# Second FFN in the block form of the first: seven-product down-projections, LoRA merged through ScalarE and an accumulating DMA

## The diff under test

The second FFN gets the schedule of the first. After the up-products of chunks 0 to 3 a pass adds the down-projections of chunks 0 and 1 with all eight products; chunks 2 to 9 go through four down blocks of seven products; chunk 10 is a tail at the end, from which the outputs are stored. One set of functions (`steady`, `block`, `p1` to `p7`) now serves both FFNs. For the blocks from the third on, the LoRA's product is scaled and copied from PSUM to a new tile `delta` by ScalarE, and a DMA from GpSimd's queue adds `delta` to the raw weights; VectorE no longer does that addition, but still makes the four sums of the weights, and now also the sums T1 to T4 of the gated data. In the first FFN's last block some VectorE work is put in another order. `delta` shares its space with small tiles used earlier.

```diff
+BLOCKS = ([(0,) + b for b in [("u", 0), ("u", 1), ("u", 2), ("u", 3), ("u", 4), ("d", 0), ("d", 1),
+                              ("u", 5), ("u", 6), ("u", 7), ("u", 8), ("d", 2), ("d", 3), ("u", 9)]]
+          + [(1,) + b for b in [("u", 2), ("u", 3), ("u", 4), ("u", 5), ("u", 6), ("d", 0), ("d", 1),
+                                ("u", 7), ("u", 8), ("u", 9), ("u", 10), ("d", 2), ("d", 3)]])
+F2 = 14
+LAST, END = F2 - 1, len(BLOCKS) - 1
...
 # GpSimd
+            def merge_by_dma(q):
+                for p in (P_ONE[q], P_TWO[q]):
+                    pool.wait_ge(raw_in[SLOT[p]], raw_count(p))
+                pool.wait_ge(delta_out, merged_by_dma(q))
+                pool.dma_start(merge_region(q), delta[:], accum_op=ALU.add).then_inc(merged_in, 16)
...
 # ScalarE
+            def delta_hi(q):
+                n = merged_by_dma(q)
+                if n == 1:
+                    act.wait_ge(lora_ready, HALVES)
+                else:
+                    act.wait_ge(merged_in, 16 * (n - 1))
+                act.wait_ge(merge_done, MERGE["block", q] + 1)
+                nc.scalar.activation(delta[:], PS[:, 6:8, :].rearrange("p b n -> p (b n)"), ACT.Copy,
+                                     scale=SCALING).then_inc(delta_out, 1)
...
+            def steady(q):
+                s, c = chunk_of(q - 1)
+                up = is_up(q - 1)
+                odd = up and c % 2 == 1
+                if q < END:
+                    part1_hi(q + 1, p4_done, q)
+                copy_bc(q)
+                if F2 < q <= END - 2:
+                    delta_hi(q + 2)
                 if odd:
+                    t23_hi(s, c)
+                elif up and is_up(q):
+                    t1_hi(s, c)
+                copy_e(q)
...
 # VectorE
+            def steady(q):
...
+                if not up:
+                    x_out(q - 1, "c")
                 else:
+                    if q != F2 + 2:
+                        mul0(s, c)
                     if odd:
+                        t23_sums(s, c)
+                    elif c < TAIL[s]:
+                        t1_sum(s, c)
+                if q < END:
+                    sums(q + 1)
+                    part1_lo(q + 1)
                 if odd:
+                    t23_lo(s, c)
+                elif up and is_up(q):
+                    t1_lo(s, c)
+                add_b(q)
                 if odd:
+                    b2_lo(s, c)
+                    t4_sum(s, c)
+                add_d(q)
+                if q < END:
+                    part2_lo(q + 1)
                 if odd:
+                    t4_lo(s, c)
...
                 if is_up(q):
+                    mul1(s, number(q))
                 else:
                     x_out(q, "a")
                     x_out(q, "d")
...
                     x_out(q, "b")
...
+                if q == END:
+                    w_lo(P_END, tail_w(0))
+                    x_out(q, "c")
...
             def last(q):
                 x_out(q - 1, "c")
-                s2_lo(1)
-                s2_lo(2)
-                add_b1(q)
+                for k in range(3):
+                    s2_lo(k)
+                add_b(q)
                 s2_lo(3)
                 tail_lo(0)
+                add_d(q)
                 tail_lo(1)
-                add_d1(q)
...
 # TensorE
+            def block(q):
+                p6(q)
+                if F2 < q <= END - 2:
+                    merge_block(q + 2)
+                if q == END - 1:
+                    merge_piece(P_END, 10, slice(0, D), 6)
+                p5(q)
+                p2(q)
+                p7(q)
+                if q < END and q != LAST:
+                    p1(q + 1)
+                p3(q)
+                p4(q)
...
-            for n in range(12):
...
-                half_step(n, ready[n // 6])
-            fast_chunk(6, lambda: merge_up(8), (pass_added, 5), (pass_added, 6))
...
-            for j in range(5):
-                down(0, j, down2_done)
-            for n, (h, o, cols, bank) in enumerate(OUTPUTS[KC:]):
...
-                for j in range(5):
-                    mm = product(PB[bank][:, cols], full_w(j), g_of(6 + j, h)[:, :, cols], chunk(o), j == 0, j == 4)
+            for n in range(4):
+                if n == 1:
+                    merge_block(F2 + 3)
+                if n == 3:
+                    p1(F2 + 2)
+                half_step(n, ready[n // 2])
+            for q in range(F2 + 2, END + 1):
+                block(q)
+            pe.wait_ge(w_ready, P_END + 1)
...
+            for n, (h, o, cols, bank) in enumerate(OUTPUTS):
+                pe.wait_ge(*free[n])
+                pe.wait_ge(g_ready, G_SPLIT[1, 10, h])
+                product(PB[bank][:, cols], tail_w(0), tail_g(1, 10, h)[:, :, cols], chunk(o), True, True).then_inc(down2_done, 1)
```

More of the change, by code:

```diff
@@ L99 @@
 SLOT += [0, 1, 4, 5, 3, 2, 0, 1, 4, 5, 3]
[L100 to L110, removed]
+P_CLASSIC = len(SLOT)
+SLOT += [0, 1, 3, 2]
+for _q in range(F2, len(BLOCKS)):
+    if _q == F2 + 2:
+        P_PASS = len(SLOT)
+        SLOT += [4, 5]
+    P_ONE[_q], P_TWO[_q] = len(SLOT), len(SLOT) + 1
+    SLOT += ((0, 1), (3, 2))[_q % 2]
+P_END = len(SLOT)
+SLOT.append(3)
 PIECES = len(SLOT)
@@ L133 @@
 G_SUM, G_SPLIT = {}, {}
[L134 to L146, removed]
+_sums = _splits = 0
+for _s in range(2):
+    for _c in range(2 * _s):
+        _splits += 1
+        G_SPLIT[_s, _c] = _splits
+    for _c in range(2 * _s, TAIL[_s], 2):
+        for _k, _names in ((0, ("T1",)), (1, ("T2", "T3")), (1, ("T4",))):
+            _sums += 1
+            for _name in _names:
+                G_SUM[_s, _c + _k, _name] = _sums
+        for _k, _names in ((0, ("T1",)), (1, ("T2", "T3")), (1, ("B21", "B22")), (1, ("T4",))):
+            _splits += 1
+            for _name in _names:
+                G_SPLIT[_s, _c + _k, _name] = _splits
+    for _c in range(TAIL[_s], (C1, 11)[_s]):
+        for _h in range(2):
+            _splits += 1
+            G_SPLIT[_s, _c, _h] = _splits
+MERGE = {}
+for _what in ([("chunk", 0), ("chunk", 1)] + [("block", F2 + _k) for _k in range(3)] + [("piece", P_PASS), ("piece", P_PASS + 1)]
+              + [("block", _q) for _q in range(F2 + 3, END + 1)] + [("piece", P_END)]):
+    MERGE[_what] = len(MERGE)
+MERGED = {("chunk", 0): 1, ("chunk", 1): 2, ("block", F2): 3, ("block", F2 + 1): 4,
+          ("piece", P_PASS): 5, ("piece", P_PASS + 1): 6, ("piece", P_END): 7}
 BANK_A, BANK_B, BANK_C, BANK_E = ((2, 4), (0, 2)), ((3, 5), (1, 3)), (1, 5), (0, 4)
@@ L177, in build @@
         sb("arena", [P, 28 * SLOT_BYTES // 4])
+        delta = sb("delta", [P, 2 * N])
+        DELTA_AT = AT + 28 * SLOT_BYTES
         HT = nc.alloc_sbuf_tensor_at("HT", [P, 7, 2, 2, N], F32R, offset=HT_AT)
@@ L360, in a2_raw, with side, is_up, number @@
                     .rearrange("p (b k r) -> p k b r", k=KC, b=TILES))
-        def fast(s, c):
-            return c if s == 0 else len(BLOCKS) + c - CLASSIC[1]
         def unit(s, c):
             return C1 * s + c
[L370 to L384, removed]
+        def side(q):
+            return BLOCKS[q][0]
+        def is_up(q):
+            return BLOCKS[q][1] == "u"
+        def number(q):
+            return BLOCKS[q][2]
+        def chunk_of(q):
+            return side(q), number(q)
+        def outputs(q):
+            return 4 * side(q) + number(q) + 1
+        def second_down(q):
+            return not is_up(q) and not is_up(q - 1)
+        def w_set(q):
+            return (q + side(q)) % 2
         def sum_region(q):
@@ L388, in sum_region, with merge_region, merged_by_dma, a_free @@
             return raw_flat[:, a:a + 1024]
+        def merge_region(q):
+            a = 3072 * (q % 2)
+            return raw_flat[:, a:a + 1024]
+        def merged_by_dma(q):
+            return q - F2 - 1
+        def a_free(q):
+            return (silu[0], unit(*chunk_of(q)) + 1) if is_up(q) else (out_a, outputs(q))
+        def b_free(q):
+            return (silu[1], unit(*chunk_of(q)) + 1) if is_up(q) else (out_b, outputs(q))
+        def c_free(q):
+            return (g_mul[0], unit(*chunk_of(q)) + 1) if is_up(q) else (out_c, outputs(q))
@@ new lines, in e_wait, with bank_a, bank_b, bank_c @@
+        def e_wait(q):
+            return {0: (res_added, 1), F2: (silu[1], unit(1, 1) + 1), F2 + 2: (pass_added, 5)}.get(q) or (copied_e, q)
+        def bank_a(q):
+            return PB[BANK_A[side(q)][q % 2]]
+        def bank_b(q):
+            return PB[BANK_B[side(q)][q % 2]]
+        def bank_c(q):
+            return PB[BANK_C[side(q)]]
+        def bank_e(q):
+            return PB[BANK_E[side(q)]]
+        def g_op(s, c, op):
+            return G[:, 2 * op + (c // 2 + s) % 2]
+        def g_ops(s, c, op, step, part):
+            a = 2 * op + (c // 2 + s) % 2
+            return G[:, a:a + 2 * step + 1:2 * step, part, :]
@@ L390, in g_pair @@
         def g_pair(c, part):
-            i = place(c)[1]
-            return G[:, 2 * i:2 * i + 2, part, :]
```

(257 more changed lines are left out.)

835 lines of the change are left out of this document (259 added, 576 removed).

## The computation

```python
def _L0_ffn_ref(x, w1, w3, w2, lora_A1, lora_B1, lora_A3, lora_B3, lora_A2, lora_B2):
    DIM, HID, R = 512, 1376, 16
    SCALING = 32.0 / 16.0

    def _lora_linear(x, w, a, b):
        base = jnp.einsum('bsd,od->bso', x, w)
        low = jnp.einsum('bsr,or->bso', jnp.einsum('bsd,rd->bsr', x, a), b)
        return base + low * SCALING
    h1 = _lora_linear(x, w1, lora_A1, lora_B1)
    h3 = _lora_linear(x, w3, lora_A3, lora_B3)
    g = jax.nn.silu(h1) * h3
    return _lora_linear(g, w2, lora_A2, lora_B2)

x = x + _L0_attn_ref(_L0_cond_ref(...), ...)     # routed LoRA, Taylor orders, first FFN (1248 hidden)
x = x + _L0_ffn_ref(_L0_cond2_ref(...), ...)     # slot LoRA with bias, then the FFN above
```

## Where the time went without the edit

| what | value |
|---|---|
| time, median of 3 (lowest to highest) | 448.58 us (448.51 to 448.97) |
| the profiled execution: its time, its span | 448.42 us, 446.7 us |
| VectorE busy | 324.0 us (73%), 471 instructions |
| ScalarE busy | 212.2 us (48%), 324 instructions |
| GpSimd busy | 29.3 us (7%), 51 instructions |
| TensorE's share of the chain that ended last | 95% |
| granted TensorE clock, all slices | 9 of tenths (full) |
| bytes moved by DMA, mean rate | 40.44 MB, 91 GB/s |

### Its profile

How to read it: one execution, slowest core, us unless ns; L and a number is a source line. 1 busy time by engine, 2 the same in 40 slices (tenths; PEclk the granted TensorE clock), 3 DMA queues, 4 the chain that set the end, 5 groups by cost and what they waited for, 6 DMA issues and landing times.

```text
span 446.7 us, 5568 instructions
## 1 busy us (share of the span) xinstructions
PE 441.4 (99%) x2009; PEld 363.5 (81%) x2009; DVE 324.0 (73%) x471; ACT 212.2 (48%) x324; POOL 29.3 (7%) x51
## 2 busy tenths in 40 slices
PE   8999999999999999999989999999999999999997
PEld 6788888888888888888778888888888888888886
DVE  5756699667989688896899248989853568887631
ACT  6364452345757447564565527365541124654300
POOL 1004100000001100005200000000000000000000
PEclk9999999999999999999999999999999999999999
DMA  8406800044574655657340010222201122121022
GB/s 301 132 0 195 201 0 1 12 119 117 117 190 118 147 133 121 145 138 198 109 150 6 18 48 18 70 66 61 74 2 41 57 91 66 48 66 53 1 102 87
DMA packets 20299, 40.44 MB, mean 91 GB/s; under 512 B 2672, under 2 KB 4736, under 8 KB 20272
## 3 DMA queue, kind: packets, MB, share of 16 engines
q1 hardware_dynamic: 16992, 32.51, 22.6%
q0 software_dynamic: 3280, 7.58, 9.7%
HBM read 37.98 MB, written 2.10 MB: 90 GB/s over the span
## 4 chain that ended last, share of the span: by engine, by line
PE 95%; DVE 3%; DMA 1%; ACT 0%; issue 0%; ACTq 0%
PE PS L1697 16%; PE PS L1698 16%; PE PS L1699 16%; PE PS L1562 15%; PE PS L1563 15%; PE PS L1564 15%; PE PS L1874 1%; DVE WU L938 1%; DMA X<-in_x 1%; DVE X L1180 1%; PE PS L1576 0%; PE PS L1922 0%; PE PS L1932 0%; PE PS L1933 0%; DVE S L1249 0%; DVE G L938 0%
## 5 line engine op out<-in xcount | busy, mean ns | idle before, releaser
L1697 PE MATMUL PS<-HT,WU 128*128 128x512 f32 x266 | 103.9, 391 | 1.3 <-DVE T L1123 1.0
L1698 PE MATMUL PS<-HT,WU 128*128 128x512 f32 x266 | 103.6, 389 | 0.0
L1699 PE MATMUL PS<-HT,WU 128*128 128x512 f32 x266 | 103.6, 389 | 0.0
L503 ACT ACTIVATE WU<-raw 128x256 fp32r<-128x256 f32 (+2 forms) x55 | 49.0, 897 | 31.0 <-PE PS L1699 15.1
L1697 PEld LDWEIGHTS PS<-HT,WU 128*128 128x128 f32 x266 | 50.0, 188 | 12.7 <-DVE T L1123 1.4
L938 DVE TENSOR_TENSOR WU<-raw,WU 128x256 fp32r<-128x256 f32 (+2 forms) x56 | 56.5, 1014 | 5.1 <-ACT WU L503 5.0
L1699 PEld LDWEIGHTS PS<-HT,WU 128*128 128x128 f32 x266 | 49.9, 188 | 10.5
L503 ACT ACTIVATE PS<-PS 128x512 f32<-128x512 f32 x46 | 26.8, 582 | 66.0 <-PE PS L1699 59.0
L1698 PEld LDWEIGHTS PS<-HT,WU 128*128 128x128 f32 x266 | 50.0, 188 | 10.0
L938 DVE TENSOR_TENSOR G<-T,G 128x1024 fp32r<-128x1024 f32 (+2 forms) x46 | 43.9, 967 | 12.2 <-ACT G L503 11.6
L503 ACT ACTIVATE G<-T 128x1024 fp32r<-128x1024 f32 (+2 forms) x47 | 39.8, 856 | 22.0 <-DVE T L1054 6.8
(11 more groups left out here) (170 smaller groups left out, 713.1 us busy)
## 6 DMA issues: line engine op xcount, KB each, us to landing
raw<-in_pieces SPq DMA_DIRECT2D x73, 256.0 KB, 3.0
raw<-in_parts SPq DMA_DIRECT2D x14, 512.0 KB, 3.6
raw<-in_parts POOLq DMA_DIRECT2D x14, 384.0 KB, 5.0
X<-in_x SPq DMA_DIRECT2D x8, 256.0 KB, 4.9
raw<-in_pieces SPq DMA_DIRECT2D x14, 128.0 KB, 2.8
out_x<-X SPq DMA_DIRECT2D x7, 256.0 KB, 2.0
su_raw<-in_stk_up POOLq DMA_DIRECT2D x6, 192.0 KB, 2.6
T<-in_lora_b POOLq DMA_DIRECT2D x16, 32.0 KB, 2.5
```

Source lines behind the costliest of these rows:

```text
L503: return nc.scalar.activation(o, i, ACT.Copy)
L1697: pe.matmul(bank, w[:, 1, cols], hi, start=start and kc == 0, stop=False, skip_group_check=not start)
L1698: pe.matmul(bank, w[:, 0, cols], low, start=False, stop=False, skip_group_check=not start)
L1699: mm = pe.matmul(bank, w[:, 0, cols], hi, start=False, stop=kc == 1, skip_group_check=not start)
```

## Timing with the edit

Run time stayed within half a per cent, down by 0.44%.

The changed kernel takes 446.89 us (446.62 to 447.20), where the kernel before took 448.77 us in the same comparison: 1.9 us less, a ratio of 0.9956 with a 95% interval of 0.9945 to 0.9968.

What follows compares the result with a forecast made beforehand. The prediction took TensorE, busy 99% of the span, to bound the kernel. Its terms summed as 448.6 - 5.3 - 0.7 + 2.5 + 0.6 = 445.7 us, between 442.8 and 449.0.

Steps and rivals of the forecast that it cites:

- 24 matmuls less: Second FFN's four down blocks: 168 matmuls of 512 columns in place of 192, at 0.22 us each, 5.3 us less.
- first FFN's last block, addition ahead of a split: First FFN's last block: an addition moved ahead of a weight split removes most of a 1.0 us wait, 0.7 us less.
- waits inside the second FFN's blocks: Four blocks after odd up-chunks: VectorE's last split and an addition come late by 0.5 to 0.8 us each, 2.5 us more.
- from the last matmul's start to the end: End of the kernel: output additions bunched behind a tail of 24 matmuls cost another 0.6 us.
- The strongest rival: One-buffer `delta` loop: with a 9 us landing, ten blocks stall, about 453 us; slower by over 0.2% had chance 0.15.

## Looking back

### Why the prediction was right, and where its terms were off

The main cause of the measured 1.9 us is that the second FFN's down-projections need 24 matmuls less, on an engine that is busy 98% of the span. Doing 24 matmuls again in the down blocks, with all else kept, put the time at 452.65 us, 5.8 us above the changed kernel; in the traces, starts aligned, that is 5.4 us, which is 24 times the 0.227 us between starts. With the 0.8 us gained in the first FFN that makes 6.2 us; 4.2 us of them were lost again, 3.4 us to waits for VectorE and 0.8 us to a burst of outputs at the end.

The terms, each as forecast and as the traces show it (us):

| term | forecast | measured |
|---|---|---|
| 24 matmuls less | -5.3 | -5.4 |
| first FFN's last block, addition ahead of a split | -0.7 | -0.8 (2.08 to 1.31) |
| waits inside the second FFN's blocks | +2.5 | +1.5 (0.10 to 1.57) |
| wait ahead of the tail for chunk 10 | none | +1.9 |
| from the last matmul's start to the end | +0.6 | +0.8 (2.87 to 3.68) |
| sum | -2.9 | -2.0 |

The two profiled spans differ by 1.68 us (446.73 to 445.05), and by 1.93 us with their starts aligned, so the sum closes within 0.1 us. Two errors of the forecast have opposite signs: the waits inside the blocks were put 1.0 us too high, and the 1.9 us ahead of the tail were left out. That the total came within 1.2 us of the forecast is in part luck.

- The matmuls were costed rightly, because the price was taken from the distance between starts and not from the 0.39 us that one lasts.

- The first FFN's last block gained 0.8 us where 0.7 had been put on one wait. By the traces alone, that wait, on the addition that was moved ahead of a weight split, became 0.6 us shorter; two others in the block became 0.5 us shorter together, and 0.36 us came new just behind it. The agreement of the totals is luck in part, and no run undoes this part of the change by itself.

- Some blocks were expected to wait for VectorE, since after an odd chunk it has more to do than the block lasts, first ahead of the seventh product and then at the last split. That is what happened: in such a block VectorE was busy 10.09 of 10.2 us, the addition ended at 393.92 us and its product started 0.25 us late, the split ended at 395.58 us and the next block started 0.16 us late, each with 0.11 us more at the following matmul. With the large split cut to a third, the waits inside the blocks fell from 1.57 to 0.80 us and vanished from three of the four such blocks.

- The size of that term was too large: 0.5 to 0.8 us had been put on each of four blocks, and they lost 0.19, 0.18, 0.65 and 0.11 us. The other 0.44 us of the 1.57 came in another block, from VectorE's order behind a wait for ScalarE. VectorE's work had been summed by durations, 11.8 us a block. But independent operations of VectorE overlap a little. Those of 512 columns last 0.69 us but start 0.60 us apart (395.50 and 396.10 us), the 1536-wide one lasts 1.75 us and the next starts 1.67 us after it. In the worst block the same sixteen operations took 10.68 us from the first start to the next block's first (386.02 to 396.70). The block itself had been put at 9.8 us; undisturbed, it lasts 10.0 us (from the LoRA's first small matmul at 336.05 us to the next block's at 346.08). So the excess is 0.65 us, not 2, and 0.65 us is what TensorE lost there. That block came straight behind a LoRA split (385.31 us). In two of the other three VectorE came in ahead and even idled 0.22 us for ScalarE (before 328.55 and 348.83 us), which fits their smaller loss.
- The LoRA's return to VectorE had been priced by durations too, at 3 to 9 us: eleven additions of 1.22 us cost 2.3 us. In that run's trace TensorE waits five times ahead of the LoRA's small matmuls, four times for 0.26 to 0.36 us in the block behind a heavy one and once for 0.98 us. That the lighter blocks take up the rest is inferred from these places and not shown by itself.

- The wait ahead of the tail was not in the sum at all. Chunk 10's weight is needed by the first matmul behind the last block, but VectorE, in order, splits it only after three output additions of that block: the split started at 435.14 us, and TensorE, done with the block's last start at 433.83 us, resumed at 435.88 us. With the split moved ahead of those additions the wait vanished and the kernel took 446.02 us. The step that failed was to cost the outputs behind the tail and not what stands in front of it; the order in the diff showed it.

- Of the 1.9 us of that wait only 0.9 us reached the median when it was removed, and 1.2 us the aligned spans; from the last matmul's start to the end it then took 4.48 us in place of 3.68. Behind the wait stands the next limit: nine output additions of VectorE without a gap, and their stores. In the changed kernel these additions start 0.68 us apart, as three matmuls do, and each store lands 2.0 to 2.2 us after its issue. With the wait removed they start 0.60 us apart, seven of the nine for 256 KB each, and the landing takes 2.0 to 2.6 us. The DMA of that run from 434 to 445 us, by slices of 0.275 us, runs mostly at 340 to 425 GB/s with its engines nine tenths busy, where 256 KB every 0.60 us would be 437 GB/s:

```profile
DMA  0020000000000079999999999999999999500000
GB/s 0 0 60 0 0 0 0 0 0 0 0 0 0 0 290 357 425 365 387 373 372 387 395 380 358 395 373 410 372 365 380 365 339 347 194 0 0 0 0 0
```

- The strongest rival, a loop through the one buffer for the LoRA's product, did not come true. ScalarE's copy takes 1.02 us and the 512 KB accumulation landed after 5.7 us (4.9 to 6.3), near the 6.5 us that had been worked out. From the copy's start to the landing it took 6.5 to 7.9 us, so the loop stays well under the block's 10.0 us. Putting the merge back on VectorE made the kernel slower, 449.14 us, level with the kernel before: the merge by ScalarE and DMA is worth 2.3 us, without which nothing is left of the gain.

### What to carry to other kernels

On a kernel that one engine bounds, price what goes from the distance between that engine's starts; price what the feeding engines gain in the same way, block by block and in their program order, because an engine at its limit in one block in two cost tenths of a microsecond each time here and not what its durations add up to. Look at both ends of a restructured stage: the operand for the first work behind it has to be made ahead of whatever can wait, and outputs that used to be spread over a long stage can turn into a burst that stores and additions bound, as here. Moving an addition from a full engine to a less loaded one and a DMA paid here because it let another saving through.

### What the runs showed of the hardware

- After each wait TensorE lost some 0.11 us more: the first matmul behind it lasted 0.50 us in place of 0.39, and the next started 0.34 us after it in place of 0.227 (393.97 and 394.31 us).
- Waits shorter than a matmul's 0.39 us hardly show as idle time on the page; of 1.57 us inside the second FFN's blocks the list of waits has one line of 0.2 us.
- An accumulation of 512 KB from SBUF onto SBUF landed after 5.7 us (median of 11), one of 384 KB from HBM after 5.0 us (median of 14).
- Output stores of 256 KB that came every 0.68 us each landed 2.0 to 2.2 us after issue; every 0.60 us, the time grew to 2.6 us.
- The start of the program varies by itself: the first residual addition came between 88.69 and 89.29 us in the profiled executions of the changed kernel and its four variants, which differ only in work behind it. For differences of half a microsecond, spans have to be aligned.
